# A decoder of attention, feed-forward and gated cell, staged as an unrolled pipeline of three stages

### Which function is being tuned?

```python
def reference(x, ctx_1024, ...):                       # x 16 x 112 x 256, ctx 16 x 375 x 256, float32
    x = layernorm(x + state_space(x))                  # "x1": a recurrence over the 112 steps
    x = layernorm(x + decoder(x, ctx_1024))            # "x2"
    x = layernorm(x + gated_cell(x))                   # the output
    return x

def decoder(y, Z):
    sa = attention(y, y, y, causal=True)
    y = layernorm(y + sa, g1, beta1)
    ca = attention(y, Z, Z, causal=False)
    y = layernorm(y + ca, g2, beta2)
    h = relu(einsum('bsd,df->bsf', y, w1) + b1)        # 256 -> 1024
    return layernorm(y + einsum('bsf,fd->bsd', h, w2) + b2, g3, beta3)

def gated_cell(x):                                     # T=16 batches are the steps of this recurrence
    c = in_c
    for xt in x:                                       # xt is 112 x 256
        f, i = sigmoid(xt @ wf.T + c @ uf.T + bf), sigmoid(xt @ wi.T + c @ ui.T + bi)
        c = f * c + i * tanh(xt @ wc.T + c @ uc.T + bc)
    return tanh(einsum('tbi,oi->tbo', x, wo) + c @ uo.T + bo)
```

### What does the change do?

The decoder's loop is written out in full. Its step i does the attention of pair i + 2, the feed-forward of pair i and the gates of pair i - 1; the attention of pairs 0 and 1 is interleaved ahead of step 0, and only the gates of pair 7 are left after step 7. The products of the gates with x2 (`gates_x`) and with the cell state (`gates_c`) become separate stages. Layer-norm moments of a pair share one variance and one power operation, the feed-forward result of a pair shares one PSUM bank, and the gates use three banks.

The feed-forward weights, the norm weights, the context of pairs 0 and 1 and most rows of pairs 0 to 3 are loaded while the scan runs, into buffers that both parts share. The last 16 rows of pairs 0 and 1 are copied inside SBUF, and the scan no longer waits for its last stores. x2 is written straight to its place in the array of all rows, which takes the place of a ring buffer of the scan, so the copies through `fresh` go; the output products of pairs 5 to 7 stay in PSUM, and TensorE adds the base to them. The final tail goes by pairs instead of groups of four.

The core of the diff (new lines; the lines taken out are those of the kernel above):

```diff
+            def load_weights():
+                sp.dma_start(shared.w1[:, :, :], a["L0_xattn_w1"].rearrange("(h p) f -> p h f", p=P)).then_inc(weights_in, 16)
+                sp.dma_start(shared.w2[:, :, :], a["L0_xattn_w2"].rearrange("(c p) d -> p c d", p=P)).then_inc(weights_in, 16)
+                sp.dma_start(shared.vectors[:, :], a["vectors"]).then_inc(weights_in, 16)
+            def load_context():
+                for c in range(CH):
+                    sp.wait_ge(decay_turned[c], (BLOCKS - 1) * TB - 1)
+                sp.dma_start(shared.norm_w, a["row_vectors"].unsqueeze(0).broadcast_to([L, 8, D])).then_inc(context_in, 16)
+                for p in range(2):
+                    sp.dma_start(shared.ctx_cols[p], a["ctxT"][2 * p:2 * p + 2].rearrange("b (h p) s -> p (b h) s", p=P))\
+                        .then_inc(context_in, 16)
+                    sp.dma_start(shared.ctx_rows[p], a["ctx_1024"][2 * p:2 * p + 2].rearrange("b (k s) d -> s (b k) d", s=S // 3))\
+                        .then_inc(context_in, 16)
+            def load_rows():
+                for c in range(CH):
+                    sp.wait_ge(x1_stored[c], 16 * (BLOCKS - 1))
+                sp.dma_start(x_rows[0:LAST, 0:4].rearrange("t p j d -> t (p j) d"),
+                             x1[0:8, 0:LAST, :].rearrange("b t d -> t b d")).then_inc(rows_in, 16)
             for k in range(BLOCKS):
                 if k + 2 < BLOCKS:
                     for q in range(3):
                         store_b(k + 2, q)
+                if k == BLOCKS - 1:
+                    load_context()
                 if k:
                     store_x1(k - 1)
+                if k == BLOCKS - 3:
+                    load_weights()
                 if k + 2 < BLOCKS:
                     for c in range(CH):
                         for q in range(3):
...
                         sp.wait_ge(input_done[c], (k + 1) * TB)
                     load_v(k + 2)
                     load_b(k + 2)
+            load_rows()
+            sp.wait_ge(weights_in, 3 * 16)
+            sp.wait_ge(context_in, 5 * 16)
+            sp.wait_ge(rows_in, 16)
+            sp.wait_ge(normed_done[0], BLOCKS)
+            sp.dma_start(x_rows[LAST:L, 0, 0, :], normed[0][0:TB, :]).then_inc(first_rows[0], 16)
             store_x1(BLOCKS - 1)
-            for c in range(CH):
-                sp.wait_ge(x1_stored[c], 16 * BLOCKS)
...
+            act.wait_ge(normed_done[0], BLOCKS)
+            act.dma_start(x_rows[LAST:L, 0, 1, :], normed[0][TB:2 * TB, :]).then_inc(first_rows[1], 16)
+            for j in range(2):
+                act.dma_start(x_rows[LAST:L, 1, j, :], normed[0][(2 + j) * TB:(3 + j) * TB, :]).then_inc(second_rows, 16)
...
+FINAL = (5, 0, 1, 6, 2, 3, 7, 4)
+BY_POOL = (1, 3)
+BY_ACT = 6
...
+        ff2_ps = pb("ff2_ps")
+        gate_ps = [pb(f"gate_ps{g}") for g in range(GATES)]
+        wo_ps = {PAIRS - 3: att_ps[0], PAIRS - 2: att_ps[1], PAIRS - 1: ff1_ps[1]}
+        in_sbuf = PAIRS - len(wo_ps)
...
+        def att_bank(p, j):
+            return gate_ps[j] if p == 1 else att_ps[j]
+        def gate_out(j, g, m):
+            bank = gate_ps[1] if g == 2 else gate_ps[2 * j]
...
+            def load_context(p):
+                for j in range(2):
+                    sp.wait_ge(cross_mixed[j], p - 1)
+                if p >= 4:
+                    sp.wait_ge(ctx_in[p % 2], 32 * ((p - 2) // 2))
+                sp.dma_start(ctx_cols[p % 2], a["ctxT"][2 * p:2 * p + 2].rearrange("b (h p) s -> p (b h) s", p=P))\
+                    .then_inc(ctx_in[p % 2], 16)
+                sp.dma_start(ctx_rows[p % 2], a["ctx_1024"][2 * p:2 * p + 2].rearrange("b (k s) d -> s (b k) d", s=SC))\
...
+            for c in range(CH):
+                sp.wait_ge(x1_stored[c], 16 * BLOCKS)
+            sp.dma_start(shared.x_rows[LAST:L, 2:4].rearrange("t p j d -> t (p j) d"),
+                         x1[4:8, LAST:L, :].rearrange("b t d -> t b d")).then_inc(later_rows, 16)
             sp.dma_start(gate_w[:, :, :, :, :], a["gateT"].rearrange("(h p) (w g n) -> p h w g n", p=P, w=2, g=4))\
                 .then_inc(gate_w_in, 16)
...
+            for p in range(2, PAIRS):
+                load_context(p)
+                if p + 2 < PAIRS:
+                    load_rows(p + 2)
...
+            def gates_x(r, j):
...
+                        pe.wait_ge(y2_cols_done[i], 2)
+                for g in range(GATES):
+                    if g == 0 and r:
+                        pe.wait_ge(gates_tanh, GATES * DH * (2 * r + j - 2) + 2 * DH)
...
+            def gates_c(r, j):
+                pe.wait_ge(cell_done, 2 * r + j + 1)
...
+            turn_x1(0)
+            self_scores(0)
+            turn_x1(1)
+            self_turn(0)
+            self_mix(0)
+            self_scores(1)
+            turn_y1(0)
+            self_turn(1)
+            cross_scores(0)
+            self_mix(1)
+            cross_turn(0)
+            cross_mix(0)
+            turn_y1(1)
+            cross_scores(1)
+            turn_y2(0)
+            feed_forward_1(0, 0)
+            cross_turn(1)
+            for i in range(PAIRS):
+                p, r = i + 2, i - 1
+                if i > 1:
+                    feed_forward_1(i, 0)
+                if p < PAIRS:
+                    turn_x1(p)
+                if i != 1:
+                    feed_forward_1(i, 1)
+                if i == 0:
+                    cross_mix(1)
+                if p < PAIRS:
+                    self_scores(p)
+                feed_forward_1(i, 2)
+                feed_forward_1(i, 3)
+                if i == 0:
+                    turn_y2(1)
+                if p < PAIRS:
+                    self_turn(p)
+                if r >= 0:
+                    turn_x2(r)
+                feed_forward_2(i, 0, 0)
+                if p < PAIRS:
+                    self_mix(p)
+                feed_forward_2(i, 0, 1)
+                feed_forward_2(i, 1, 0)
+                if p < PAIRS:
+                    turn_y1(p)
+                feed_forward_2(i, 1, 1)
+                if p < PAIRS:
+                    cross_scores(p)
+                if i == 0:
+                    feed_forward_1(1, 0)
+                if r >= 0:
+                    gates_x(r, 0)
+                if p < PAIRS:
+                    cross_turn(p)
+                if r >= 0:
+                    gates_c(r, 0)
+                if p < PAIRS:
+                    cross_mix(p)
+                if i == 0:
+                    feed_forward_1(1, 1)
+                if r >= 0:
+                    gates_x(r, 1)
+                    output_x(r)
+                    gates_c(r, 1)
+                if p < PAIRS:
+                    turn_y2(p)
+            r = PAIRS - 1
+            turn_x2(r)
+            gates_x(r, 0)
+            gates_c(r, 0)
+            gates_x(r, 1)
+            output_x(r)
+            gates_c(r, 1)
             pe.wait_ge(cell_done, B + 1)
...
             for hf in range(DH):
...
+                mm = pe.matmul(gate_ps[0][0:L, 0:D], cell2[:, hf, :], gate_w[:, hf, 1, 3, :],
                                start=(hf == 0), stop=(hf == DH - 1))
             mm.then_inc(u_done, 1)
+            pe.wait_ge(base_done, 1)
+            for p in sorted(wo_ps):
+                for j in range(2):
+                    mm = pe.matmul(wo_ps[p][0:L, j * D:(j + 1) * D], ident_l, base[:, :], start=False, stop=(j == 1))
+                mm.then_inc(base_added, 1)
...
+            self_softmax(0)
+            self_inverse(0)
+            attention_residual(0, 0)
+            attention_moments(0, 0)
+            self_softmax(1)
+            attention_normalise(0, 0)
+            self_inverse(1)
+            attention_residual(0, 1)
+            attention_moments(0, 1)
+            cross_largest(0)
+            attention_normalise(0, 1)
+            cross_inverse(0)
+            attention_residual(1, 0)
+            attention_moments(1, 0)
+            cross_largest(1)
+            attention_normalise(1, 0)
+            cross_inverse(1)
+            for i in range(PAIRS):
+                p, r = i + 2, i - 1
+                if i == 0:
+                    attention_residual(1, 1)
+                    attention_moments(1, 1)
+                if p < PAIRS:
+                    self_softmax(p)
+                if i == 0:
+                    attention_normalise(1, 1)
+                if p < PAIRS:
+                    self_inverse(p)
+                    attention_residual(0, p)
+                    attention_moments(0, p)
+                    attention_normalise(0, p)
+                    cross_largest(p)
+                feed_moments(i)
+                if p < PAIRS:
+                    cross_inverse(p)
+                outer_moments(i)
+                normalise_x2(i)
+                if r >= 0:
+                    cell(r, 0)
+                if p < PAIRS:
+                    attention_residual(1, p)
+                    attention_moments(1, p)
```

(159 more changed lines are left out.)

852 lines of the change are left out of this document (363 added, 489 removed).

### What did one profiled run look like?

One profiled execution on the slowest core, in us unless ns is written; L12 is line 12 of the kernel. 1 busy time (PEld: TensorE's weight loads), 2 busy tenths in 40 slices (PEclk: granted clock), 3 DMA queues, 4 the chain that ended last, 5 costly groups with the idle time before them and its releaser, 6 DMA issues.

```text
span 666.5 us, 11395 instructions
## 1 busy us (share of the span) xinstructions
PE 585.9 (88%) x3488; PEld 473.6 (71%) x3488; DVE 436.9 (66%) x1450; ACT 386.8 (58%) x1070; POOL 257.3 (39%) x451
## 2 busy tenths in 40 slices
PE   7649999999999999999267999999999999999730
PEld 5337777777777777776136898989898988888720
DVE  4968888888888888887243646473646556452366
ACT  4789999999999999754023152433333242433133
POOL 2326566666666665645002222212121212212134
PEclk9959999999999999999558999999999999999975
DMA  7777250805326080000495140403131212200003
GB/s 254 189 174 185 68 124 10 199 3 150 60 80 131 17 191 1 16 1 17 118 277 167 30 120 28 116 24 103 45 90 57 79 62 63 70 28 15 15 15 110
DMA packets 58585, 58.36 MB, mean 88 GB/s; under 512 B 18048, under 2 KB 55040, under 8 KB 56000
## 3 DMA queue, kind: packets, MB, share of 16 engines
q1 hardware_dynamic: 58144, 57.52, 32.2%
q0 software_dynamic: 400, 0.36, 0.4%
HBM read 40.52 MB, written 13.68 MB: 81 GB/s over the span
## 4 chain that ended last, share of the span: by engine, by line
PE 41%; DVE 3%; SPq 3%; DMA 2%; issue 1%; ACT 1%; POOL 0%; POOLq 0%; DVEq 0%
PE gate_ps L1319 13%; PE ff_ps L1300 8%; PE ff_ps L1288 8%; PE att_ps L1269 3%; PE att_ps L1256 3%; DMA x_att<-x 2%; PE ff_ps L1325 2%; PE att_ps L1222 1%; PE att_ps L1245 1%; DVE all_rows L968 1%; SPq L1028 1%; PE att_ps L1235 1%; SPq L1011 1%; PE att_ps L1263 1%; DVE fin_stats L1570 1%
## 5 line engine op out<-in xcount | busy, mean ns | idle before, releaser
L290 POOL TENSOR_TENSOR scale<-clamped,minus_half 128x1 f32<-128x1 f32 x224 | 119.7, 548 | 115.3 <-DVE clamped L696 114.9
L1053 POOL TENSOR_TENSOR ln_rstd<-ln_var,minus_half_b 112x1 f32<-112x1 f32 x64 | 41.0, 647 | 230.2 <-DVE ln_var L1437 230.2
L686 DVE SCALAR_TENSOR_TENSOR x_cols<-decayed,scale,input_ps 128x256 f32<-128x256 f32 x224 | 107.6, 481 | 29.1 <-POOL scale L290 18.1
L519 PE MATMUL y_ps<-x_cols,turned_c 128*128 128x256 f32 x448 | 116.3, 382 | 0.0
L511 PEld LDWEIGHTS norm_ps<-sumsq,const 128*128 128x128 f32 x448 | 68.0, 190 | 55.8 <-ACT x_cols L432 49.1
L418 ACT ACTIVATE ring<-dt_cols,a_bias,a_scale 128x256 f32<-128x256 f32 x192 | 105.0, 599 | 0.0
L432 ACT ACTIVATE x_cols<-x_cols 128x256 f32<-128x256 f32 x224 | 92.3, 412 | 21.2 <-DVE x_cols L686 20.7
L692 DVE TENSOR_TENSOR decayed<-x_cols,decay_ps 128x256 f32<-128x256 f32 x222 | 92.3, 416 | 0.5 <-issue 0.5
L498 PE MATMUL decay_ps<-const,ring 128*128 128x128 f32 x444 | 89.9, 317 | 1.2 <-DVE decayed L692 0.5
L511 PE MATMUL norm_ps<-sumsq,const 128*128 128x1 f32 x448 | 83.1, 255 | 3.8 <-ACT x_cols L432 2.1
L519 PEld LDWEIGHTS y_ps<-x_cols,turned_c 128*128 128x128 f32 x448 | 78.1, 194 | 5.9
(11 more groups left out here) (154 smaller groups left out, 920.4 us busy)
## 6 DMA issues: line engine op xcount, KB each, us to landing
b_wide<-b_image SPq DMA_DIRECT2D x7, 1024.0 KB, 11.6
v_rows<-v_pieces SPq DMA_DIRECT2D x7, 1024.0 KB, 7.7
ctx_cols<-in_ctxT SPq DMA_DIRECT2D x16, 375.0 KB
ctx_rows<-in_ctx SPq DMA_DIRECT2D x16, 375.0 KB
v_pieces<-v_all SPq DMA_DIRECT2D x28, 192.0 KB, 3.0
all_rows<-fresh SPq DMA_DIRECT2D x16, 224.0 KB, 4.3
b_image<-v_rows SPq DMA_DIRECT2D x2, 1024.0 KB, 6.9
w<-in_L_xattn_w SPq DMA_DIRECT2D x2, 1024.0 KB, 12.6
```

The source lines that it names most:

```text
L290: g.tensor_tensor(scale[c][:, k % 2, s:s + 1], clamped[c][:, :], minus_half[:, 0:1], ALU.pow)\
L519: pe.matmul(y_ps[c][:, k % 2 * D:(k % 2 + 1) * D], turned_c[:, c, s * P:(s + 1) * P], h[c][T % 2], start=(s == 0), stop=(s == TB - 1)).the ...
L686: dve.scalar_tensor_tensor(out=h[c][T % 2], in0=decayed[c][:, :], scalar=last, in1=input_ps[c][:, 0:D], op0=ALU.mult, op1=ALU.add).then_in ...
```

### What were the times without the change?

| what | value |
|---|---|
| time, median of 3 runs | 669.74 us (669.33 to 669.87) |
| the profiled execution's own time | 668.28 us |
| its span in the profile | 666.5 us |
| TensorE (PE) busy in the span | 585.9 us, 88% |
| VectorE (DVE) busy | 436.9 us, 66% |
| ScalarE (ACT) busy | 386.8 us, 58% |
| GpSimd (POOL) busy | 257.3 us, 39% |

### What was expected?

It took TensorE to bound the decoder from the second pair on; -5.5 (front) - 3 (back) - 0.5 (tail) + 4 (fill 3, stray waits 1) = -5 us, so 664.5 us, range 654 to 671.5.

### What happened to the run time?

Change in run time: -0.41%.

| | time, us | ratio to the kernel before, 95% interval |
|---|---|---|
| kernel before, 17 runs | 669.33 median | 1 |
| changed kernel, 17 runs | 666.70 median | 0.9959 (0.9944 to 0.9973) |

The change makes the kernel faster by 0.41%, 2.7 us. The profiled execution of the changed kernel took 667.42 us, its span is 665.6 us.

The account below looks back on a forecast made before the run.

Parts of the forecast that it names:

- the two ends: The only places where time could be gained: before the decoder's first transpose, and after the last loop step.
- The fill: Attention of two pairs before any feed-forward, engines in order, no gates to hide pair 2's normalisation: about 3 us lost.
- The front: From the scan's last rows to the decoder's first transpose: copies inside SBUF and early loads bring it to about 324, 5.5 us gained.
- The steps: Five full decoder steps, nearly all matmuls on TensorE, none taken away: still about 35 us each.
- stray waits: Odd waits in the decoder's steps, charged as 1 us lost.
- The strongest case against the forecast: Normalisations behind VectorE's feed-forward statistics idle TensorE 2 us per full step, fill costs 4 us more: 678 us; slower 0.16.
- The back: Epilogue after the last loop step, 32 us for about 26 us of matmuls; gates one pair behind gain about 3 us.
- The tail: After the last gates: base additions shrink but statistics come in eight groups, so about 0.5 us gained.

### Why was the prediction right, and which of its terms were not?

The forecast was 5 us faster; it became 2.7 us faster. The direction was right for the reason given: the full steps stayed bound by TensorE, most of the time gained came from the two ends, and the fill of the pipeline gave part of it back. That the sum came near is in part luck. The fill cost some 7 us more than it was charged with, and the other terms together gained some 5 us more than they were put at.

**The main cause.** Two parts work against each other. The front (weights, norms, context and rows loaded during the scan, no wait for the scan's last stores) earns all of the gain: with nothing else of the change the kernel took 662.2 us, 0.93% less than before. The pipeline of three stages together with the new tail costs time: with the front undone and these kept, the kernel took 673.5 us, 0.55% more than before (0.33 to 0.77%). Both together are 0.41% less. The pipeline without the tail was not tried.

**The front, forecast at 5.5 us.** It measured 6.2 us. The trace shows 4.8 us between the scan's last rows and the first transpose (8.94 us before, 4.17 us after), a little less than forecast. With the front alone the attention of pair 0 also became 2.1 us shorter (26.4 to 24.3 us), 1.2 us of it because VectorE no longer waited for the norm weights at the first scores. The forecast left the second piece out.

**The steps, forecast to stay at 35 us with 1 us of stray waits.** TensorE remained the bound: between 420 and 560 us it is busy in all 140.0 us, and no wait appeared. A step takes 34.66 us instead of 35.12; why it became shorter was not looked into. The strongest case against the forecast, 2 us of idle time in each full step behind VectorE's norms, did not occur.

**The fill, charged with 3 us.** This is the term that was most mis-sized. Pair 0's attention became 5.7 us longer (26.4 to 32.1 us), because products, softmax and residuals of pair 1 stand between its steps on engines that work in order. The longest wait in it is one of 3.78 us: the scores of pair 0's cross attention were done at 342.27, and VectorE came to their maximum at 345.44, after the residual and moments of pair 1. No run tried that order the other way. Then, in the first step, VectorE does pair 0's norms and x2 ahead of pair 2's second layer norm, and TensorE waits 3.36 us. The forecast named this place but gave it too little: with that layer norm and pair 3's softmax maximum moved first the kernel took 661.3 us, 4.6 us less than the changed kernel. How much the whole fill costs is worked out and not measured by itself. With the front undone the kernel lost 3.7 us against the one before. By the traces the tail gained 2.4 us, five full steps some 2.3 us and the back 2.5 us, so the fill costs some 10 to 11 us, over three times the charge.

**The back, forecast at 3 us.** It gained about 2.5 us by the traces. Before, the last feed-forward and gates took 32.0 us (604.43 to 636.44), where an undisturbed pass of them takes 25.9 us in the changed kernel: 6.1 us too long. After, the last gates took 16.5 us with the turn of x2 ahead of them (621.39 to 637.92) instead of some 12.9 (12.5 and 0.4 for that turn): 3.6 us too long. With gates one pair behind, more than the cell's chain stayed open: ScalarE, in order, worked through pair 6's gate functions before it copied x2 of pair 7, and TensorE waited 1.72 us. With that copy moved first the kernel measured 2.1 us less than the changed kernel. With the copy moved at the end, the layer norm moved in the first step and one feed-forward product moved ahead of it, the kernel took 660.5 us, 1.3% less than the kernel before. The front alone gives 0.93% of that. The rest, 2.8 us with an uncertainty of 2.6 us, is about what the tail gained by the trace (2.4 us), so it is not shown that the pipeline itself pays for its fill.

**The tail, forecast at 0.5 us.** It gained 2.4 us in the trace (30.1 to 27.7 us after the last gates). The base additions take 2.96 us instead of 5.65 us. Two and a half additions of 1,024 elements a row instead of three explain 0.6 us of that. Most of the rest is a single addition. In the kernel before, GpSimd made the fourth addition in the same stretch, as its timeline shows. The rows behind it give count, shortest, median and longest ns of VectorE's additions, with the first and the last start, for the window 641 to 642.3 us, for 640 to 643 us and for all three; the last row is that of the changed kernel:

```profile
641.29 3.39 POOL L968 TENSOR_TENSOR all_rows<-all_rows,base 112x1024 f32<-112x1024 f32 x1 [17.94 <-DMA all_rows<-fresh]
...
L968 DVE TENSOR_TENSOR all_rows<-all_rows,base x1: 1226/1226/1226, 641.3 to 641.3; 112x1024 f32<-112x1024 f32 x1
...
L968 DVE TENSOR_TENSOR all_rows<-all_rows,base x2: 1226/2300/3373, 641.3 to 642.4; 112x1024 f32<-112x1024 f32 x2
...
L968 DVE TENSOR_TENSOR all_rows<-all_rows,base x3: 1212/1226/3373, 641.3 to 645.7; 112x1024 f32<-112x1024 f32 x3
...
L1661 DVE TENSOR_TENSOR ring<-ring,base x3: 683/1218/1225, 643.2 to 645.5; 112x1024 f32<-112x1024 f32 x2, 112x512 f32<-112x512 f32 x1
```

VectorE's first addition, begun 0.03 us ahead of GpSimd's, took 1.23 us. Its second ran from 642.4 to about 645.8, 3.37 us, and ended 1.1 us behind GpSimd's end at 644.68. The third took 1.21 us. In the changed kernel GpSimd does nothing in this stretch, and the two additions of this size take 1.22 us each. The Trainium skill, page "SBUF — State Buffer", section "SBUF: two separate sides", says that VectorE and GpSimd share a pair of ports, held by one for a whole instruction, and that a VectorE operation with two SBUF inputs can have to wait for it. The trace agrees: the one addition that began while GpSimd's was under way is 2.1 us longer than the others. In the kernel with the front alone, whose tail is the old one, the three take 1.21, 1.22 and 3.37 us again. A run that takes away GpSimd's addition alone was not made.

**The clock.** The low clock behind the waits was left out of the forecast. In the profiled execution of the changed kernel it was granted at 0.58 for 8 us after the wait of 3.36 us, between its two levels of 1.2 and 2.4 GHz, and feed-forward products that take 3.21 us elsewhere took 4.96 us. With both waits closed the kernel gained less than that one trace promised (6.3 us against 10.3 us). Single executions differ by about as much as the moves gain: with both waits closed two took 658.1 us at a mean granted clock of 0.951 and two 663.0 us at 0.944; with the front undone three took 668.8 to 669.7 us at 0.948 and seven 673.0 to 675.0 us at 0.934 to 0.941. What puts an execution into one group or the other stays open.

### What carries over to other kernels?

Where the loop itself is bound by one engine, deeper staging wins little in the steps (here 0.46 us of 35.1), and it pays for its fill at the ends: price the first steps one by one, with the order of each in-order engine, rather than by one pair's chain. Loads moved into an earlier stage are worth measuring alone, since they may earn more without the rest of the change. In the first and last steps, let each engine do first what the bounding engine waits for next; the order that is right in the full steps need not be right there.

### What did the runs show of the hardware?

The fill of the changed kernel and that of the changed kernel with the copy of x2 moved at its end are the same instructions, yet the clock rose at different times: in the stretch from 8 to 16 us after the first transpose it was granted at 0.78 in the one, and at 0.50 in the other (window, its length, busy us of PE, PEld, DVE, ACT and POOL, granted clock, DMA share, GB/s):

```profile
331.99:339.99 8.00, 5.28 (x17) 3.29 (x17) 3.86 (x17) 1.98 (x8) 0.79 (x1) 0.50 0.00 0
```

From the first transpose to the end of the first two steps it then took 104.7 us (325.77 to 430.49) in the one and 108.9 us (323.99 to 432.90) in the other. So in this stretch, where TensorE works with gaps, the time of one execution says little to within some 4 us, and differences there need many runs. The Trainium skill, page "TensorE: Matmul & The Clock Gate", section "Part 1: The HAM clock gate (the "warmup" mystery)", says that the clock has two levels, 1.2 and 2.4 GHz, and that the moment of the change varies with where the first matmul falls; the stretches here, 0.50 and 1.00 with means between, agree with the two levels. That the moment hangs on the first matmul no run here shows.
